# Score and exp loop of attention: from pairs of heads with 1024-column exps to groups of four heads with 512-column exps

### What is the reference?

```
xn = layernorm(x)
latent = xn @ w_kv_down                  # rank 128
k, v = split(latent @ w_kv_up)           # 16 heads of 64
q = xn @ w_q
att = softmax(causal(q k^T / 8))         # over 4096 keys
x = x + (att v) @ w_out
x = x + experts(layernorm(x))            # top 6 of 32, and a shared expert
```

### Which lines change?

The heads go in groups of four in place of pairs. Each head has one bank of 512 columns in place of two, and exp is run on each chunk of 512 in place of up to 1024. The transposes of the previous group are emitted ahead of the group's first score matmul; the two halves of its value matmul come after the first two chunks.

```diff
-    exp_pair_done = [0, 0]
+    exp_quad_done = [0, 0, 0, 0]
...
-        ngrp = (nk5 + 1) // 2
         exp_last = {}
-        for hp in range(9):
+        for qd4 in range(5):
             todo = []
-            if hp >= 1:
-                pA = 2 * (hp - 1)
-                todo.append(("tp", pA))
-                todo.append(("tp", pA + 1))
-                if hp >= 2 and hp % 2 == 0:
-                    todo.append(("av", (hp - 2) // 2, 0))
-                    todo.append(("av", (hp - 2) // 2, 1))
+            if qd4 >= 1:
+                for j in range(4):
+                    todo.append(("tp", 4 * (qd4 - 1) + j))
+                todo.append(("av", qd4 - 1, 0))
+                todo.append(("av", qd4 - 1, 1))
...
-            if hp == 8:
+            while todo and todo[0][0] == "tp":
+                run_blob()
+            if qd4 == 4:
                 while todo:
                     run_blob()
                 continue
-            hA, hB = 2 * hp, 2 * hp + 1
-            p2 = {hA: {}, hB: {}}
+            heads = [4 * qd4 + j for j in range(4)]
+            p2 = {h: {} for h in heads}
             mask_cnts = {}
             for kj in range(nk5):
                 last = (kj == nk5 - 1)
-                for h in (hA, hB):
-                    pp = (h % 2) * 1024
-                    sl = pp + (kj % 2) * 512
-                    if kj >= 2:
-                        TEN.wait_ge(sS.h, p2[h][(kj - 2) // 2])
+                for h in heads:
+                    pp = (h % 4) * 512
+                    if kj >= 1:
+                        TEN.wait_ge(sS.h, p2[h][kj - 1])
                     else:
-                        TEN.wait_ge(sS.h, exp_pair_done[h % 2])
-                    ins = TEN.matmul(pbS[:, sl:sl + 512],
+                        TEN.wait_ge(sS.h, exp_quad_done[h % 4])
+                    ins = TEN.matmul(pbS[:, pp:pp + 512],
                                      qt_sb[:, h * 128:(h + 1) * 128],
                                      latT[:, kj * 512:(kj + 1) * 512],
                                      start=True, stop=True)
...
-                    if kj % 2 == 1 or last:
-                        grp = kj // 2
-                        glen = 1024 if kj % 2 == 1 else 512
-                        if last:
-                            SCA.wait_ge(sV.h, mask_cnts[h])
-                        else:
-                            SCA.wait_ge(sP.h, pe_mm)
-                        Sout = (Ssb, Ssb2, Ssb3, Ssb4)[h % 4]
-                        ins = SCA.activation(out=Sout[:, grp * 1024: grp * 1024 + glen],
-                                             in_=pbS[:, pp:pp + glen],
-                                             func=AF.Exp, scale=one_sb[:], bias=nmx8[:, h:h + 1],
-                                             accum_out=Lbuf[:, h * 8 + grp: h * 8 + grp + 1])
-                        p2[h][grp] = sS.inc(ins)
-                        exp_last[h] = p2[h][grp]
-                if kj % 2 == 1 and not last and todo:
+                        SCA.wait_ge(sV.h, mask_cnts[h])
+                    else:
+                        SCA.wait_ge(sP.h, pe_mm)
+                    Sout = (Ssb, Ssb2, Ssb3, Ssb4)[h % 4]
+                    ins = SCA.activation(out=Sout[:, kj * 512: (kj + 1) * 512],
+                                         in_=pbS[:, pp:pp + 512],
+                                         func=AF.Exp, scale=one_sb[:], bias=nmx8[:, h:h + 1],
+                                         accum_out=Lbuf[:, h * 8 + kj: h * 8 + kj + 1])
+                    p2[h][kj] = sS.inc(ins)
+                    exp_last[h] = p2[h][kj]
+                if not last and todo:
                     run_blob()
             while todo:
                 run_blob()
```

More of the change, by code:

```diff
@@ L516, in build_nc @@
                         mslice = mask_sb[:, slot * 1024 + (qs % 2) * 512: slot * 1024 + (qs % 2) * 512 + 512]
-                        ins2 = VEC.tensor_tensor(out=pbS[:, sl:sl + 512], in0=pbS[:, sl:sl + 512],
+                        ins2 = VEC.tensor_tensor(out=pbS[:, pp:pp + 512], in0=pbS[:, pp:pp + 512],
                                                  in1=mslice, op=ALU.add)
                         mask_cnts[h] = sV.inc(ins2)
-                    if kj % 2 == 1 or last:
-                        grp = kj // 2
-                        glen = 1024 if kj % 2 == 1 else 512
-                        if last:
-                            SCA.wait_ge(sV.h, mask_cnts[h])
-                        else:
-                            SCA.wait_ge(sP.h, pe_mm)
-                        Sout = (Ssb, Ssb2, Ssb3, Ssb4)[h % 4]
-                        ins = SCA.activation(out=Sout[:, grp * 1024: grp * 1024 + glen],
-                                             in_=pbS[:, pp:pp + glen],
-                                             func=AF.Exp, scale=one_sb[:], bias=nmx8[:, h:h + 1],
-                                             accum_out=Lbuf[:, h * 8 + grp: h * 8 + grp + 1])
-                        p2[h][grp] = sS.inc(ins)
-                        exp_last[h] = p2[h][grp]
-                if kj % 2 == 1 and not last and todo:
+                        SCA.wait_ge(sV.h, mask_cnts[h])
[9 more added lines that the diff above has]
+                if not last and todo:
                     run_blob()
@@ L537, in build_nc @@
                 run_blob()
-            for h in (hA, hB):
-                exp_pair_done[h % 2] = exp_last[h]
+            for h in heads:
+                exp_quad_done[h % 4] = exp_last[h]
                 exp_done_cnt[h] = exp_last[h]
```

### What did one profiled run look like?

How to read it: one execution, slowest core, us unless ns; L and a number is a source line. 1 busy time by engine, 2 the same in 40 slices (tenths; PEclk the granted TensorE clock), 3 DMA queues, 4 the chain that set the end, 5 groups by cost and what they waited for, 6 DMA issues and landing times.

```text
span 5418.0 us, 60898 instructions; the slowest of 8 cores (5387.0 to 5418.0 us)
## 1 busy us (share of the span) xinstructions
PE 4188.9 (77%) x22104; PEld 2054.0 (38%) x22512; DVE 2034.2 (38%) x2967; ACT 1189.0 (22%) x2025; POOL 245.7 (5%) x314
## 2 busy tenths in 40 slices
PE   0447677766766652179999799999599999799998
PEld 0224344433333321134444344444344444344444
DVE  2444344444444443723333233333233333233333
ACT  2015455545444422001111011111011111011110
POOL 0000000000000000000000000000000000000000
PEclk9668888888788775589999899999699999899999
DMA  7430000000000005159999789999489999699996
GB/s 184 131 124 1 9 9 9 9 9 9 10 15 14 11 20 128 55 104 148 149 151 154 112 140 150 151 152 154 109 140 151 151 152 152 103 151 151 156 144 121
DMA packets 248268, 540.47 MB, mean 100 GB/s; under 512 B 9904, under 2 KB 12080, under 8 KB 247984
## 3 DMA queue, kind: packets, MB, share of 16 engines
q0 software_dynamic: 222304, 450.19, 51.6%
q1 hardware_dynamic: 25680, 86.37, 5.1%
HBM read 953.14 MB, written 16.78 MB: 179 GB/s over the span
## 4 chain that ended last, share of the span: by engine, by line
PE 71%; DVE 9%; DMA 8%; issue 6%; ACT 5%; DVEq 1%; SPq 0%; POOL 0%; ACTq 0%; another core or an unknown queue 0%; POOLq 0%
PE pbB L868 16%; PE pbS L875 16%; PE pbS L914 16%; PE pbB L455 5%; ACT bigE L528 5%; PE pbS L509 5%; PE pbt L436 4%; DVE bigA L443 2%; DMA xstage<-yout 2%; DMA xstage<-xseq 2%; DMA bigB<-wguT 2%; PE pbB L574 2%; DMA bigC<-wsdT 1%; DVE pbS L517 1%; PE pbB L775 1%
## 5 line engine op out<-in xcount | busy, mean ns | idle before, releaser
L868 PE MATMUL pbB<-bigA,bigB 128*128 128x512 bf16 x4018 | 968.0, 381 | 43.7 <-DMA bigB<-wguT 39.5
L875 PE MATMUL pbS<-bigA,bigB 128*128 128x512 bf16 x4012 | 962.7, 380 | 4.4
L914 PE MATMUL pbS<-bigD,bigC 128*128 128x512 bf16 x4012 | 889.4, 379 | 4.4
L883 ACT ACTIVATE latkm<-pbB 128x512 bf16<-128x512 f32 x512 | 305.8, 597 | 2425.4 <-PE pbB L868 2379.8
L528 ACT ACTIVATE bigE<-pbS,nmx,one_sb 128x1024 bf16<-128x1024 f32 (+1 forms) x640 | 711.3, 1115 | 499.1 <-PE pbS L509 286.5
L887 DVE TENSOR_TENSOR latkm<-pbS,latkm 128x512 bf16<-128x512 f32 x512 | 353.9, 691 | 1154.9 <-PE pbS L875 1154.9
L868 PEld LDWEIGHTS pbB<-bigA,bigB 128*128 128x128 bf16 x4096 | 401.7, 98 | 529.2 <-issue 51.2
L875 PEld LDWEIGHTS pbS<-bigA,bigB 128*128 128x128 bf16 x4096 | 401.8, 98 | 486.8 <-issue 6.4
L914 PEld LDWEIGHTS pbS<-bigD,bigC 128*128 128x128 bf16 x4096 | 400.8, 98 | 483.3
L509 PE MATMUL pbS<-latT,qt_sb 128*128 128x512 bf16 x1060 | 372.8, 450 | 245.0 <-ACT bigE L528 240.4
L923 DVE TENSOR_TENSOR bigE<-pbS,bigE 128x1024 f32<-128x1024 f32 x256 | 313.5, 1224 | 567.3 <-PE pbS L914 567.3
(11 more groups left out here) (112 smaller groups left out, 1781.9 us busy)
## 6 DMA issues: line engine op xcount, KB each, us to landing
bigB<-wguT POOLq DMA_DIRECT2D x128, 2048.0 KB, 20.1
bigC<-wdT POOLq DMA_DIRECT2D x128, 1024.0 KB, 24.5
xstage<-xseq SPq DMA_DIRECT2D x64, 512.0 KB, 4.1
xstage<-yout SPq DMA_DIRECT2D x48, 512.0 KB, 4.1
xstage<-xown SPq DMA_DIRECT2D x32, 512.0 KB, 3.5
yout<-xstage POOLq DMA_DIRECT2D x32, 512.0 KB, 4.1
xownst<-xown SPq DMA_DIRECT2D x16, 512.0 KB, 4.2
bigB<-wsgT POOLq DMA_DIRECT2D x4, 2048.0 KB, 21.1
```

Of the source, the lines that this page charges most:

```text
L868: ins = TEN.matmul(pbB[:, gsl:gsl + 512], wgu_slot(e % 2)[:, cc * 1024 + gp * 128: cc * 1024 + (gp + 1) * 128], xn2T[:, cc * 2048 + T0: cc ...
L875: ins2 = TEN.matmul(pbS[:, gsl:gsl + 512], wgu_slot(e % 2)[:, cc * 1024 + (4 + gp) * 128: cc * 1024 + (5 + gp) * 128], xn2T[:, cc * 2048 + ...
L883: ins = SCA.activation(out=hsilu[:, gsl:gsl + 512], in_=pbB[:, gsl:gsl + 512], func=AF.Silu)
L914: ins = TEN.matmul(pbS[:, qh + m * 512: qh + (m + 1) * 512], wd_slot(2 * (pr % 2) + ei)[:, gp * 1024 + hc * 128: gp * 1024 + (hc + 1) * 12 ...
```

### What were the times without the change?

| | |
|---|---|
| time, median of 2 runs | 5910.49 us (5842.92 to 5978.07) |
| the profiled execution's own time | 5419.6 us |
| span of its slowest core | 5418.0 us |
| granted TensorE clock, mean of each core | 0.884 to 0.887 |
| TensorE busy, of the span | 4188.9 us (77%) |
| VectorE busy | 2034.2 us (38%) |
| ScalarE busy | 1189.0 us (22%) |
| attention's output adds (line 583), 16 of them | first at 574.8 us, last at 2079.5 us |

### What was expected?

No engine was full in the attention stage; TensorE and ScalarE take turns. Pauses, small-exp loops and protruding value blobs added some 5.4 us per seven-chunk group, 180 us over all tiles, on 5910 us: 6090 us, range 5950 to 6230.

### Did it help?

Run time went up by 2.7%.

The change made the kernel slower by 2.7%: the ratio of the time after to the time before is 1.0274, with a 95% interval from 1.0240 to 1.0307. The median after is 5560.77 us (11 runs).

What follows compares the result with a forecast made beforehand.

Steps and rivals of the forecast that it cites:

- a pause of 9.5 us: Attention stage, seven chunks: ScalarE idles 9.5 us per four heads while transposes run ahead of the next group's first score matmul.
- 33.5 us for a group of four with seven chunks: Attention stage: 9.5 us pause, 21.6 us exp loop and 2.4 us of value blobs sticking out, against 28.1 us now.
- 20 us for such a tile: Seven-chunk query tile: growth of 20 us, from some 5.4 us for each group of four heads.
- 10.4 us of evictions: Pause term: evictions of eight transposed blocks at 0.65 us each need 10.4 us for four heads with seven chunks.
- 2.3 us of exps still running: Pause term, subtracted: three exps still running on ScalarE as the transposes begin, 2.3 us.
- 1.4 us to the first exp: Pause term, added: a first score matmul and its wait, 1.4 us.
- the base: Whole kernel: time before taken as 5910 us, to which the added 180 us were set for 6090 us.
- its 180 us: Attention stage: estimated growth over all query tiles, all on the path, since nothing behind the stage overlaps with it.
- The scaling over tiles: Attention stage: 20 us at seven chunks scaled by chunks, 8 to 1, two tiles each, little at 1 to 3: 180 us.
- 179 us more of ScalarE: Attention stage: 512 large and 128 small exps (about 708 us) become 1152 small ones (887 us).
- a loop of 28 small exps: Group of four heads with seven chunks: 28 exps at 0.77 us each, 21.6 us.
- The rival that the prediction called the strongest: Attention stage: three exps hide each score matmul; all 222.4 us of TensorE waits vanish, 180 us come: about 5870 us; no separate chance.

### Why was the prediction right in its direction and wrong in its time?

**The cause of the loss is the order.** All transposes of four heads run ahead of the next scores, and ScalarE has nothing to do meanwhile. With the transposes put back between the scores (which takes two more exp buffers), and groups of four and small exps kept, the kernel took 5383.68 us: 0.993 of the kernel before on the same chip, where the changed kernel has 1.0274. The difference, 3.4% or about 186 us, is the price of the order, the lower clock that came with it included. ScalarE's idle time ahead of its exps was 235.5 us in that kernel and 436.1 us in the changed one. In pairs, moving the transposes ahead of the scores and nothing else cost 333 to 337 us.

The prediction named this mechanism and came close where it looked: it had a pause of 9.5 us and 33.5 us for a group of four with seven chunks, and the trace has 10.93 and 34.20 us; it had 20 us for such a tile, and the two of them grew by 20.1 and 20.5 us. A part of this was luck. The pause was put together from 10.4 us of evictions, less 2.3 us of exps still running, plus 1.4 us to the first exp. The trace has 12.48, 2.03 and 0.48 us: TensorE and VectorE wait for each other in the transposes, some 0.5 us at each turn, and a shorter way to the first exp hid 0.9 us of that miss. And the tile was taken as four groups that grow alike. On core 3 the four grew by 5.4, 6.7, 6.8 and 2.5 us, counted from first exp to first exp (the last to the first operation of the next tile), since the last of them has no pause behind it and only a longer end of the tile; the start of the tile gave back 0.9 us.

**The step that failed is the base.** The prediction took 5910 us as the time before and set its 180 us on it, to 6090. Yet the profiled execution had taken 5419.6 us, and all the rows of the sum came from that one. Eight further runs put the median before at 5413.39 us; the kernel after took 5560.77 us, below the range that began at 5950. The two times of before differed from each other by 2.3%, and from the profiled run by 8 to 10%; the range should have held both bases. Set on 5413 us, the same 180 us would have given 5593 us. As a ratio the forecast was 1.030, and 1.0274 was measured.

**The scaling over tiles was too high by some 40 us.** The sum took the seven-chunk tile and scaled it down to "little" at 1 to 3 chunks, 180 us in all. The stage grew by 137.8 us. The tiles with 8 to 5 chunks grew by 38 to 42 us a pair, 158.8 us together; those with 4 to 1 shrank by 21.0 us together. The largest miss is at 4 chunks: scaled from 20 us at seven chunks, two such tiles were to grow by some 23 us, an estimate, and they shrank by 7.7. At 4 chunks a group of four takes 17.57 us after (1666.17 to 1683.74) and 17.75 us before (1516.24 to 1533.99): the kernel before had one place there to hide a blob behind exps, and ran the rest of its blobs behind the loop anyhow, with ScalarE waiting 3.71 us for the next scores. With 5 and 6 chunks there are two such places, with 7 and 8 three, and two blobs of transposes to fill them. So the same edit costs nothing where there was little overlap to lose.

**The small exps were counted as a loss, and are a gain.** The prediction opened with 179 us more of ScalarE, and this stood in its sum as a loop of 28 small exps, 21.6 us for four heads. It is real as work (145.6 us more busy time in the stage) and wrong as a price. With exps of 512 columns alone, in pairs and with the old order, the kernel became faster, ratio 0.9866 (0.9838 to 0.9895), 73 us. ScalarE's idle time ahead of its exps fell from 495.0 to 263.4 us, which is more than the work that was added. And with one exp of 1024 columns for each two heads in the changed order the time stayed as it was (1.0295 against 1.0274). The rival that the prediction called the strongest, that the waits of TensorE for exps vanish, was in part real: they fell from 227 to 154 us in the changed kernel, but not enough to outweigh the order. ScalarE's books (busy 145.6 us more, idle 7.9 us less) name the wrong culprit: its wait for masked chunks fell from 212.3 to 32.7 us, its wait for scores rose from 282.6 to 403.2 us and its wait at the tile ends from 466.7 to 520.1 us, so that the idle time looks unchanged and the loss looks like work.

**The clock was left out.** In the stage the granted clock fell from 0.82 to 0.77, at 5 chunks from 0.81 to 0.67. With a useless matmul added behind each score matmul of chunks 2 and up, the clock was 0.90 in the stage and the ratio about 1.016 in place of 1.0274, one execution and no interval. So some 60 us came back with the higher clock. As 0.90 lies above the 0.82 of the kernel before, this is not the exact share of the fall from 0.82 to 0.77; and 1.6% of loss stood even so, which the clock by itself can't explain. The rows of core 3 of the changed kernel show how it goes. In a loop of seven chunks TensorE has one score matmul to do for each exp of 0.76 us, and the granted clock is 1.00 from 1051 to 1054 us and 0.50, the low one of the two levels (1.2 GHz), from 1057 to 1063. The transposes that follow start at 0.50 and are at 0.88 on average from 1066 to 1069. In the tile of 5 chunks the clock is 0.50 in the loop from 1394 to 1405.8 us and in all transposes behind it, from 1406 to 1418, where 20 of them span 2.54 us; with 7 chunks 16 of them span 1.05 us once the clock is up. The Trainium skill, "TensorE: Matmul & The Clock Gate", Part 1, says that the low level is the default and that activity releases it. The trace agrees: with the added matmuls the clock in the stage rose from 0.77 to 0.90. The same page of the Trainium skill, in its section on psum-queue depth-cycling, tells of brief idle times between groups of matmuls that make the clock go to and fro. The trace agrees here too, with 1.00, 0.50 and 0.88 within 18 us; here the idle times lie between single score matmuls that wait for exps. This part isn't independent of the order, since with the order undone the clock was back at 0.82.

How the parts add up, each against the kernel before: small exps alone -1.3%; groups of four on top of them, with the transposes between the scores, -0.7% (so the groups cost 0.6%, and ScalarE's wait at the tile ends, where the last four heads are transposed in place of the last two, is 526.6 us there against 468.1 with pairs); transposes ahead of the scores +2.7% (so the order costs 3.4%, of which up to about 1.1% came back with the clock at 0.90). In pairs the same order costs 6%, with wide exps (5758.66 against 5421.79 to 5425.17 us) and with small ones (5655.5 to 5687.4 against 5324.5 to 5349.9 us, by spans of cores). Why pairs pay nearly twice as much was not isolated. They have eight groups a tile and not four, with shorter pauses (ScalarE's longest wait for scores is 7.7 us with wide exps, and 12.2 in the changed kernel), and a lower clock in the stage (0.73 with wide exps, against 0.77).

### What carries over to other kernels?

When two engines take turns, a block of work on one is free only while the other has work queued; ask of every block that is moved what the other engine holds at that moment, and price it by the pause it opens (here 10.93 us for a group of four heads with seven chunks). Ask too how many places there were to hide it, for where there was one, nothing was lost. A growth of an engine's busy time that equals the loss proves nothing: undo the size and the order one at a time. And when the times of before disagree among themselves or with the profiled run, forecast a ratio, and let the range hold each of the bases.

### What did the runs show of the hardware?

- **Smaller pieces won although together they cost more.** Run in pairs of heads with the transposes between the chunks, exps of 512 columns made the kernel 1.3% faster than exps of 1024. Two exps of 512 columns take 1.51 us by their starts (1424.02, 1424.78 and 1425.53 us on core 3 of the changed kernel), one of 1024 takes 1.19 us. The Trainium skill, "ScalarE: Activation LUTs", section "What ACT_TABLE_LOAD costs", gives a fixed part for each activation, a part for each operand that is a column of values, and 0.833 ns an element. With two such operands, and the overlap that it states, my estimate from it is 706 ns for 512 columns and 1132 ns for 1024; the trace has some 50 to 60 ns more for both, here with a row sum.
- **Useless matmuls made a kernel faster.** TensorE had more to do, was granted 0.90 in place of 0.77 in the stage, and the whole took about 1.1% less (5508.69 us, one execution, against 5560.77).
- **The clock fell in the middle of a loop.** TensorE had one score matmul of 512 columns for each exp of 0.76 us; its granted clock was 1.00 from 1051 to 1054 us and 0.50 from 1057 to 1063, and the transposes behind it began at 0.50.
